# Products with the values issued for two key tiles together in every second unit

**Profiler page.** One profiled execution on the slowest core, in us unless ns is written; L12 is line 12 of the kernel. 1 busy time (PEld: TensorE's weight loads), 2 busy tenths in 40 slices (PEclk: granted clock), 3 DMA queues, 4 the chain that ended last, 5 costly groups with the idle time before them and its releaser, 6 DMA issues. The chain is left out here.

```text
span 582.6 us, 12263 instructions; the slowest of 8 cores (578.9 to 582.6 us)
## 1 busy us (share of the span) xinstructions
PE 544.1 (93%) x4598; PEld 219.6 (38%) x4598; DVE 472.3 (81%) x802; ACT 393.1 (67%) x775; POOL 214.1 (37%) x287
## 2 busy tenths in 40 slices
PE   4799878999999999999999999999969899999994
PEld 1347621132322332232323232323325556556662
DVE  2686879899999999999999999994336976786565
ACT  1585500699999998999999999998764365243322
POOL 9153612023256235524642464245301332233230
PEclk9997955699999999999999999999979999999999
DMA  7444920425745674577468646841010000001001
GB/s 211 131 146 94 127 66 2 67 42 102 132 66 104 109 124 70 89 129 100 97 105 137 97 90 113 131 87 45 2 50 1 0 1 2 0 1 38 1 1 36
DMA packets 35313, 42.88 MB, mean 74 GB/s; under 512 B 8307, under 2 KB 25845, under 8 KB 35254
## 3 DMA queue, kind: packets, MB, share of 16 engines
q1 hardware_dynamic: 34614, 41.46, 38.8%
q10 hardware_dynamic: 640, 0.64, 0.5%
HBM read 33.02 MB, written 6.56 MB: 68 GB/s over the span
## 5 line engine op out<-in xcount | busy, mean ns | idle before, releaser
L986 DVE TENSOR_REDUCE mx<-s 128x1 f32<-128x1024 f32 x256 | 296.9, 1216 | 11.0 <-PE s L1121 9.5
L963 ACT ACTIVATE pt<-s 128x512 f32<-128x512 f32 x512 | 272.8, 601 | 27.9 <-PE s L1137 25.2
L1121 PE MATMUL s<-ka,qa 64*128 64x512 f16 x512 | 170.0, 408 | 6.0 <-DVE mx L986 2.9
L1161 PE MATMUL acc<-pt,v 128*32 128x256 f32 x2048 | 164.7, 394 | 0.9
L1137 PE MATMUL s<-qa,ka 64*128 64x512 f16 x512 | 161.4, 387 | 0.6 <-issue 0.2
L1161 PEld LDWEIGHTS acc<-pt,v 128*32 128x32 f32 x2048 | 41.0, 108 | 101.1 <-ACT pt L963 64.7
L1137 PEld LDWEIGHTS s<-qa,ka 64*128 64x128 f16 x512 | 35.4, 93 | 103.7 <-ACT pt L963 79.8
L1807 PE MATMUL gu<-x_hi,gu_w 128*128 128x512 f16 x232 | 73.6, 378 | 0.0
L1384 POOL TENSOR_TENSOR h_lo<-hh,h_hi 128x512 f16<-128x512 f32 x31 | 35.9, 1160 | 97.5 <-ACT h_hi L1436 97.5
L1475 ACT ACTIVATE sg<-gu 128x512 f32<-128x512 f32 x31 | 18.5, 596 | 71.3 <-PE gu L1807 68.7
L874 POOL TENSOR_TENSOR mb<-mfull,down 128x8 f16<-128x8 f32 x16 | 3.5, 221 | 159.6 <-DVE mfull L990 159.6
(11 more groups left out here) (284 smaller groups left out, 612.8 us busy)
## 6 DMA issues: line engine op xcount, KB each, us to landing
qa<-s_q SPq DMA_DIRECT2D x96, 128.0 KB, 4.4
ka<-s_k SPq DMA_DIRECT2D x96, 64.0 KB, 4.6
qa<-em SPq DMA_DIRECT2D x134, 16.0 KB, 1.8
s_k<-parts SPq DMA_DIRECT2D x8, 256.0 KB, 2.1
s_wide<-em SPq DMA_DIRECT2D x15, 128.0 KB, 4.9
qa<-s_wide SPq DMA_DIRECT2D x30, 64.0 KB, 4.3
gu_w<-in_gate SPq DMA_DIRECT2D x15, 128.0 KB, 4.0
gu_w<-in_up SPq DMA_DIRECT2D x15, 128.0 KB, 3.9
```

What stands on the lines that cost most here:

```text
L963: nc.scalar.activation(pt[:, tile % PTS], s2[:, entry % RINGS], ACT.Exp, scale=1.0 / SCORE_UNIT).then_inc(s2_free, 1)
L986: nc.vector.reduce_max(mx[:, h % TINY, tq, half:half + 1], s1[:, entry % 2].rearrange("p a k -> p (a k)"), AX_X).then_inc(s1_free, 1)
L1121: mm = nc.tensor.matmul(s1[:, entry % 2, w % 2], qa[0:ROWS, h % 2, kc, tq * P:(tq + 1) * P], ka[0:ROWS, h % 2, kc * CHUNK:(kc + 1) * CHUNK ...
L1161: last = nc.tensor.matmul(acc[i * VW:(i + 1) * VW, h % 2], v[:, h, k], probs, start=(k == 0), stop=(k == KT - 1))
```

**Old kernel.**

| what | value |
|---|---|
| median of 3 runs (lowest, highest) | 584.6 us (582.85, 585.64) |
| profiled execution, slowest core | 582.6 us |
| cores of the profiled execution | 578.9 to 582.6 us |
| TensorE busy, 150 to 350 us | 199.0 of 200 us, granted clock 1.00 |
| VectorE busy, 150 to 350 us | 193.8 of 200 us |
| ScalarE busy, 150 to 350 us | 184.5 of 200 us |
| reduction of a pair of maxima products (L986) | 256 in all, mean 1216 ns |
| exponential of one score tile (L963) | 512 in all, mean 601 ns |
| from one head to the next, by the same reduction of each | 19.76 us |

**Reference program.**

```python
hi = jnp.einsum('bnqd,bnkd->bnqk', Qs, Ks) * SCALE
...
attn = jnp.exp(hi - max_vals[bidx, qblk][..., None])
hi_out = zeros.at[bidx, qblk].add(jnp.einsum('bnqk,bnkd->bnqd', attn, Vs))
hi_norm = zeros.at[bidx, qblk].add(attn.sum(-1))
low_attn = jnp.exp(low - row_max - 10000.0 * hi_mask) * BLK
low_out = jnp.einsum('bnm,bmd->bnd', low_attn, Vh)
...
x = layernorm(x + attention(x)); x = layernorm(x + ffn(x))
```

**Change tried.**

`times_v` is no longer called in every unit. Units with an even number call none; units with an odd number call it for two key tiles in a row, three and two units old (before: two units old in every unit). The number of products, their operands and the two calls after the last unit stay as they are. `low_times_v` and `shift` stand in a unit with an even number (`LOW_AT` is 20 steps, two to a unit), `fold` ahead of one.

```diff
                     if tile is not None:
                         h, r = divmod(tile, TILES)
-                        if tile >= V_LAG * QCH:
-                            times_v(tile // QCH - V_LAG)
+                        if tile >= V_LAG * QCH and tile // QCH % 2:
+                            for n in range(2):
+                                times_v(tile // QCH - V_LAG - 1 + n)
                         if r == LOW_AT:
                             low_times_v(h)
```

**Estimate beforehand.** The loop over VectorE's two buffers was to bound the changed attention: 0.7 us more per head, about 0.4 us given back, leaving +0.3 us over about 14.5 heads, +4 us, so 588.5 us, between 574 and 597 us.

**Effect.** The kernel now needs 3.5% more time.

The change makes the kernel slower: 605.9 us (604.3 to 607.9, ten executions) against 584.9 us, a ratio of 1.035 with a 95% interval of 1.033 to 1.037. That is 21 us more, outside the range of 574 to 597 us.

What follows compares the result with a forecast made beforehand.

Steps and rivals of the forecast that it cites:

- In the attention TensorE sets the pace: Attention, kernel before: TensorE is the bound, a plain unit lasting 1.11 us from one first product to the next.
- One switch between score products and value products saved in two: Attention, TensorE: a switch there and back costs about 0.19 us; two units fall from 2.21 to about 2.02 us.
- A loop over VectorE's two buffers: Attention: uneven supply to VectorE's two buffers makes a 4.59 us loop over two cycles, 2.30 us each against 2.21 us.
- the 0.7 us forecast: Attention, per head: loss from the loop over VectorE's buffers, 8 x 0.09 = 0.7 us more.
- 0.4 us was forecast: Attention, per head: once-a-head lumps meet some 0.3 us of TensorE slack each, which gives back about 0.4 us.
- The strongest other side: Attention: buffers let VectorE and ScalarE ride over bursts, TensorE stays bound; about 570 us; chance of faster 0.29.

**Why the prediction was wrong.**

**The main cause** is the ring of three score tiles, and the runs show it. The change makes TensorE issue four score products between two bursts (a burst: the value products of two key tiles in a row), and the fourth can only start when ScalarE has emptied the tile of the first: 0.48 us from the start of that score to its exponential, 0.60 us of exponential, 0.05 us on, then 0.32 us to the burst and 1.01 us to the next scores, 2.46 us for a cycle of two units instead of 2.21 us. That took the kernel from 584.9 to 605.9 us. With room made for it at no cost in time (606.3 us), a fourth score tile alone brought the changed kernel down to 587.9 us, and a cycle without once-a-head work from 2.46 to 2.28 us. With VectorE's reduction halved and three tiles kept, the cycle stayed at 2.46 us.

**"In the attention TensorE sets the pace": right for a plain unit, not for the whole.** In the kernel before, a fourth tile and half the reduction left the plain unit at 1.11 us, though VectorE then waited 0.41 us for each pair. But the head fell from 19.76 to 19.20 us, and the stretch before the first head's normalisation from 53.5 to 45.3 us, so ring and VectorE did cost something there.

**One switch between score products and value products saved in two, taken as 0.19 us for two units: right in kind, too small, and it does not come in every cycle.** With a fourth tile and half the reduction in the changed kernel, the undisturbed cycle was 1.97 us against 2.21 us, 0.24 us less. The Trainium skill, TensorEngine Tiling (Array Packing), Key Properties, says that a change of tiling mode drains TensorE. These runs agree in so far as leaving out one switch there and back in every two units saved 0.24 us; they do not show the drain itself.

**A loop over VectorE's two buffers, reckoned at 2.30 us a cycle: near in size, not the longest, and not by the way described.** The loop had VectorE wait 0.44 us for its product once in two cycles. In the changed kernel with a fourth score tile VectorE ran almost without a pause instead (193.6 of 200 us busy), two reductions in 2.3 us around a cycle of 2.28 us: VectorE's own pace is what fits, not that wait. That this kernel took 587.9 us where 588.5 us was forecast for the one with three tiles is partly luck: the fourth tile alone also takes 4 us off the kernel before.

**The step that failed** is one that was not taken. The prediction counted VectorE's two buffers against the uneven supply, and mentioned ScalarE's only as something that might ride over the bursts. It never counted score tiles against the ring: two tiles between blocks before, four after, three to hold them. So the wait of the fourth score for the first one's exponential stood at nothing. The rows for it were at hand: 0.23 us from pair to pair, 0.30 us and 0.46 + 0.58 us to the next scores, and an exponential of 601 ns. With some 0.45 us until the exponential starts, as for the reduction, that sums to 0.45 + 0.60 + 0.30 + 1.04 = 2.4 us, above the 2.30 us of VectorE. At the measured 2.46 us, 8 x 0.25 = 2.0 us are lost per head instead of the 0.7 us forecast. The work done once a head hid 0.5 us of it (21.22 - 8 x 2.46 = 1.5 us are left of 2.0), where 0.4 us was forecast; 1.46 us remain, and over 14.6 heads 21 us. The Trainium skill, Perfetto Trace Analysis, Optimization Strategy, says that one gap repeating on the engine that should be saturated can mean too little room for the next tile. The trace agrees: in the cycles of 2.46 us the fourth score left 0.69 us after the third, 0.47 us more than the 0.22 us of the others; with the fourth tile it left after 0.31 us, behind a maxima product that waited for VectorE.

**The strongest other side, 570 us if the buffers ride over the bursts: the mechanism exists, and is smaller.** With a fourth tile and half the reduction in both orders the bursts brought a head from 19.20 to 18.74 us, and the kernel from 569 to 564 us. The 8 x 0.24 = 1.9 us per head did not arrive whole, as only four of the eight cycles of a head took 1.97 us and the rest 2.38 to 3.01 us. ScalarE is busy for 186.3 of 200 us in that run; how the rest divides among the waits around the once-a-head work was not taken apart.

**What to carry to other kernels.**

Before grouping work on the busiest engine, count for every ring it feeds how many tiles it will now issue without pause, and compare that with the ring's depth. If it is larger, add up the loop through the ring: here the first score's issue to the end of its exponential (0.48 + 0.60 us), the fourth score (0.05 us on), and all that stands behind it until the next first score (0.32 + 1.01 us), 2.46 us. Work out that loop for each consumer and take the longest, not that of the consumer with the least spare time: here VectorE, with more busy time than ScalarE, came second. In an order of issue shared by several streams, a wait of one stream delays all that stand behind it.

**What the runs showed that was not expected.**

Halving VectorE's reduction shortened a stretch that the burst does not touch. From the first reduction to the first exponential, with maxima products alone and a granted clock of 0.50, the 1.2 GHz level, the kernel before took 77.8 to 104.2 us and the changed one 80.6 to 107.0 us, 26.4 us each; with half the reduction either order took 21.1 us (73.9 to 95.0 us and 76.9 to 98.1 us). So even with TensorE at half its clock VectorE sets the pace there: 16 full reductions ran back to back in 18.87 us. In the changed kernel that clock was granted by 80 us, behind a stretch (75 to 80 us) in which TensorE was busy for 2.8 of 5 us, and was back at 1.00 by 115 us, after the score products had joined. Without this look at the stages the halved reduction, 8 us faster as a whole, would have seemed to ease the bursts, while the head's 21.22 us had not moved.

TensorE, VectorE and ScalarE were all three less busy than before (187.5, 185.3 and 167.0 of 200 us) in a kernel 3.5% slower. The busy shares alone did not tell the cause; the order of events in one cycle of 2.46 us did.
